# Attention and channel-mix layer: first group's rows moved by themselves, unread products beside the first max tiles, six score banks and a halved closing chain

## What was changed

In item 0, the first group's rows (two heads of each parity) are written to scratch and read back by themselves, in 12 writes of part of the channels; the rest of the rows is written after they have landed. The weights' second part is asked for earlier, the late items of x last, and the statistics of items 4 to 7 move from ahead of the first max tile into steps 3, 4, 7, 8 and 11 of item 0. `keep_warm` goes from 40 to 52 transposes. Beside each of the first 24 max tiles one more product of the same shape is made in the other half of the array, and, where no other product is placed, two more, one in each half; nobody reads them. In the last item, the score tiles from number 40 on go round six banks (three of them the max tiles') in place of three, and the closing chain is worked in two halves of the tokens, each with banks of its own. Semaphore declarations and GpSimd's lines are left out here.

```diff
@@ -76,6 +77,15 @@
     return back
 
 
+DRAIN = 4 * (STEPS - LEAD)
+DRAIN_BANKS = (1, 3, 2, 5, 0, 4)
+
+
+def drain_bank(tile):
+
+    return DRAIN_BANKS[(tile - DRAIN) % len(DRAIN_BANKS)]
+
+
 def rows_of(head, count):
...
+
+            if isinstance(b, int) and b == B - 1 and tile >= DRAIN:
+                n = drain_bank(tile)
+                return sc_ps[:, n, :] if n < 3 else max_ps[:, n - 3, :]
...
+        def write_heads(eng, tensor, src, of, part, heads, signal):
+
+            slots = [a for a, which in enumerate(of) if which == part]
+            step = slots[1] - slots[0] if len(slots) > 1 else 1
+            by_channel = tensor.rearrange("(c a) t -> c a t", a=NPROD)
+            for p in range(2):
+                channels = slice(HALF * p + HD * heads.start, HALF * p + HD * heads.stop)
+                eng.dma_start(by_channel[channels, slots[0]:slots[-1] + 1:step, :],
+                              src[channels, part:part + 1, :].bitcast(fp32).to_broadcast(
+                                  [HD * (heads.stop - heads.start), len(slots), T])).then_inc(signal, 16)
+
...
             sp.dma_start(w_sb[:, 0:W_V, :], weights[:, 0:W_V, :]).then_inc(qk_weights_loaded, 16)
+            sp.dma_start(w_sb[:, W_V:, :], weights[:, W_V:, :]).then_inc(weights_loaded, 16)
             sp.dma_start(x_all[:, 1:EARLY], x[1:EARLY].rearrange("b (j p) c -> p b j c", p=P)).then_inc(x_early_loaded, 16)
-            sp.dma_start(x_all[:, EARLY:], x[EARLY:].rearrange("b (j p) c -> p b j c", p=P)).then_inc(x_late_loaded, 16)
...
-            first, others = slice(0, 2), slice(2, H2)
+            second, last_groups = slice(2, 4), slice(4, H2)
             sp.wait_ge(kr_loaded, 16)
-            load_krel(first, krel_loaded[0])
+            load_krel(FIRST, krel_loaded[0])
             sp.wait_ge(rel_high_ready, 1)
-            write_part(sp, rel_scratch, rel_parts, Q_PARTS, 0, rel_written)
+            write_heads(sp, rel_scratch, rel_parts, Q_PARTS, 0, FIRST, first_rel_written)
             sp.wait_ge(rel_parts_ready, 1)
-            write_part(sp, rel_scratch, rel_parts, Q_PARTS, 1, rel_written)
+            write_heads(sp, rel_scratch, rel_parts, Q_PARTS, 1, FIRST, first_rel_written)
             sp.wait_ge(high_ready[0], 1)
-            write_part(sp, scratch[0], parts[0], Q_PARTS, 0, scratch_written[0])
+            write_heads(sp, scratch[0], parts[0], Q_PARTS, 0, FIRST, first_written[0])
             sp.wait_ge(parts_ready[0], 1)
-            write_part(sp, scratch[0], parts[0], Q_PARTS, 1, scratch_written[0])
-            sp.dma_start(w_sb[:, W_V:, :], weights[:, W_V:, :]).then_inc(weights_loaded, 16)
-            sp.wait_ge(rel_written, 32)
-            load_rows(sp, Q, KREL, rel_scratch, first, qrel_loaded[0])
-            sp.wait_ge(scratch_written[0], 32)
-            load_rows(sp, Q, 0, scratch[0], first, slab_loaded[0])
-            sp.wait_ge(scratch_written[1], 32)
+            write_heads(sp, scratch[0], parts[0], Q_PARTS, 1, FIRST, first_written[0])
+            sp.wait_ge(first_rel_written, 64)
+            load_rows(sp, Q, KREL, rel_scratch, FIRST, qrel_loaded[0])
+            sp.wait_ge(first_written[0], 64)
+            load_rows(sp, Q, 0, scratch[0], FIRST, slab_loaded[0])
+            sp.wait_ge(slab_loaded[0], 64)
+            for part in range(2):
+                write_heads(sp, rel_scratch, rel_parts, Q_PARTS, part, OTHERS, other_rel_written)
+            for part in range(2):
+                write_heads(sp, scratch[0], parts[0], Q_PARTS, part, OTHERS, others_written[0])
+            load_krel(second, krel_loaded[1])
+            sp.wait_ge(other_rel_written, 64)
+            load_rows(sp, Q, KREL, rel_scratch, second, qrel_loaded[1])
+            for n in range(2):
+                sp.wait_ge(others_written[n], 64)
             load_slab(1)
-            load_krel(others, krel_loaded[1])
-            load_rows(sp, Q, KREL, rel_scratch, others, qrel_loaded[1])
+            load_krel(last_groups, krel_loaded[2])
+            load_rows(sp, Q, KREL, rel_scratch, last_groups, qrel_loaded[2])
+            load_m(0, 0)
             load_slab(2)
             load_slab(3)
-            load_m(0, 0)
+            sp.dma_start(x_all[:, EARLY:], x[EARLY:].rearrange("b (j p) c -> p b j c", p=P)).then_inc(x_late_loaded, 16)
...
-            sp.wait_ge(y_stored, 16 * B)
+            for h in range(2):
+                sp.wait_ge(tail_y_ready, h + 1)
+                blocks = slice(2 * h, 2 * h + 2)
+                sp.dma_start(out[B - 1].rearrange("(j p) c -> p j c", p=P)[:, blocks], y_sb[:, blocks]).then_inc(y_stored, 16)
+            sp.wait_ge(y_stored, 16 * (B + 1))
...
+                tile = 4 * s + i
+                if not isinstance(b, int) or b < B - 1 or tile < DRAIN:
+                    free = n - since_bank(tile) + 1
+                    if positive(free):
+                        pe.wait_ge(probs_ready, free)
+                elif tile >= DRAIN + len(DRAIN_BANKS):
+                    pe.wait_ge(probs_ready, n - len(DRAIN_BANKS) + 1)
+                elif drain_bank(tile) < 3:
+                    last = max(t for t in range(DRAIN) if bank(t) == drain_bank(tile))
+                    pe.wait_ge(probs_ready, b * 4 * STEPS + last + 1)
+                else:
+                    last = max(t for t in range(4 * STEPS) if bank(t) == drain_bank(tile) - 3)
+                    pe.wait_ge(rows_maxed, b * 4 * STEPS + last + 1)
                 head = 4 * g + SCORE_HEADS[i]
                 part = rows_of(head, KROWS)
-                nc.tensor.matmul(sc_ps[:, bank(4 * s + i), :], K[part, head // 2, kt * P:(kt + 1) * P], Q[part, head // 2, :],
+                nc.tensor.matmul(score_ps(tile, b), K[part, head // 2, kt * P:(kt + 1) * P], Q[part, head // 2, :],
...
+            def unread(tile, parity):
+
+                g, i = tile // 16, tile % 16 // 4
+                pair = 2 * g + MAX_HEADS[tile % 4] // 2
+                part = slice(HALF * parity, HALF * parity + KMAX)
+                nc.tensor.matmul((av_ps[:, :], sc_ps[:, 2, :])[parity], Q[part, pair, i * P:(i + 1) * P], K[part, pair, :], start=True, stop=True)
+
+            def beside(tile):
+
+                unread(tile, 1 - MAX_HEADS[tile % 4] % 2)
+
+            def both_halves(tile):
+                unread(tile, MAX_HEADS[tile % 4] % 2)
+                unread(tile, 1 - MAX_HEADS[tile % 4] % 2)
+
...
-            keep_warm(40)
+            keep_warm(52)
             pe.wait_ge(parts_ready[1], 1)
             pe.wait_ge(rel_full_ready, 1)
             pe.wait_ge(weights_loaded, 16)
-            between = {2: "v", 6: "r", 10: "kf", 16: "m0", 20: "kv"}
+            between = {2: "v", 5: "r", 8: "kf", 13: "kv", 16: "m0"}
             for t in range(4 * LEAD):
                 max_tile_of(t, 0)
+                beside(t)
+                if t not in between:
+                    both_halves(t)
                 if t in between:
                     use(between[t], 0)
...
-            for name in ("o3", "onT", "out"):
-                use(name, B - 1)
+            halves = [slice(2 * h, 2 * h + 2) for h in range(2)]
+            for h, blocks in enumerate(halves):
+                pe.wait_ge(tail_raw_ready, h + 1)
+                for n, j in enumerate(range(TB)[blocks]):
+                    last = nc.tensor.transpose(max_ps[:, h, n * P:(n + 1) * P], o_raw[:, j * P:(j + 1) * P], idf[:, :])
+                last.then_inc(tail_made, 1)
+            pe.wait_ge(o_n_ready, 3)
+            for h, blocks in enumerate(halves):
+                pe.wait_ge(tail_n_ready, h + 1)
+                for n, j in enumerate(range(TB)[blocks]):
+                    last = nc.tensor.transpose(sc_ps[:, h, n * P:(n + 1) * P], o_n[:, j, :], idf[:, :])
+                last.then_inc(tail_onT_made, 1)
+            for h, (blocks, of) in enumerate(zip(halves, (max_ps[:, 2, :], sc_ps[:, 2, :]))):
+                pe.wait_ge(tail_oT_ready, h + 1)
+                for n, j in enumerate(range(TB)[blocks]):
+                    last = nc.tensor.matmul(of[:, n * P:(n + 1) * P], oT[:, j * P:(j + 1) * P], w_sb[:, W_O, :],
+                                            start=True, stop=True)
+                last.then_inc(tail_out_made, 1)
...
-                write_part(act, scratch[1], parts[1], K_PARTS, part, scratch_written[1])
+                write_heads(act, scratch[1], parts[1], K_PARTS, part, FIRST, first_written[1])
             read_out("xnT", 0)
-            act.wait_ge(scratch_written[1], 32)
-            load_rows(act, K, 0, scratch[1], slice(0, 2), slab_loaded[0])
-            for name in ("v", "r", "kf", "m0", "kv"):
+            act.wait_ge(first_written[1], 64)
+            load_rows(act, K, 0, scratch[1], FIRST, slab_loaded[0])
+            act.wait_ge(slab_loaded[0], 64)
+            for part in range(2):
+                write_heads(act, scratch[1], parts[1], K_PARTS, part, OTHERS, others_written[1])
+            for name in ("v", "r", "kf", "kv", "m0"):
```

(126 more changed lines are left out.)

## The computation

```python
xn = layernorm(x) * ln_g + ln_b          # for the attention; the channel mix has its own use of it
q, k, v = split(xn @ w_qkv + b_qkv)
rel_bias = relative_sinusoidal(t) @ w_rel          # one bias by (query - key) and head
attn = softmax(q @ k.T * scale + rel_bias[i - j])
out = (attn @ v) @ w_out + b_out
xk, xr = mixes of xn with xn of the token before
ffn = sigmoid(xr @ W_r.T) * (relu(xk @ W_k.T) ** 2 @ W_v.T)
y = x + out + ffn
```

## Where the time went without the edit

| | |
|---|---|
| time, median of 3 runs | 460.35 us (457.63 to 461.05) |
| profiled execution: time, span | 460.65 us, 458.4 us |
| TensorE (PE) busy | 425.4 us (93%) |
| VectorE (DVE) busy | 357.8 us (78%), of it 322.0 in 512 row maxima of 684 ns |
| ScalarE (ACT) busy | 329.7 us (72%), of it 276.4 in 512 exponentials of 604 ns |
| GpSimd (POOL) busy | 182.5 us (40%) |
| chain that ended last | PE 83%, DVE 9%, DMA 3%, issue 2%, ACT 2% |

### One profiled run, no edit

How to read it: one execution, slowest core, us unless ns; L and a number is a source line. 1 busy time by engine, 2 the same in 40 slices (tenths; PEclk the granted TensorE clock), 3 DMA queues, 4 the chain that set the end, 5 groups by cost and what they waited for, 6 DMA issues and landing times.

```text
span 458.4 us, 9575 instructions
## 1 busy us (share of the span) xinstructions
PE 425.4 (93%) x2566; PEld 184.1 (40%) x2566; DVE 357.8 (78%) x688; ACT 329.7 (72%) x644; POOL 182.5 (40%) x303
## 2 busy tenths in 40 slices
PE   5578999999999999999999999999999999988984
PEld 3444433344434434443434333443444443423322
DVE  6846688888888798889888888879888888889511
ACT  2110587778878888788778888888878877877771
POOL 3536235425715453444615571545344461231000
PEclk9955599999999999999999999999999999999995
DMA  8970024113422153212611342215321261111000
GB/s 228 310 196 4 0 83 163 47 44 114 143 93 83 61 181 122 82 59 76 206 59 61 109 146 96 81 61 182 121 82 59 76 205 58 62 52 51 3 23 23
DMA packets 32508, 44.75 MB, mean 98 GB/s; under 512 B 5409, under 2 KB 12961, under 8 KB 32491
## 3 DMA queue, kind: packets, MB, share of 16 engines
q1 hardware_dynamic: 31667, 43.43, 29.5%
q10 hardware_dynamic: 824, 1.12, 0.7%
HBM read 20.12 MB, written 23.04 MB: 94 GB/s over the span
## 4 chain that ended last, share of the span: by engine, by line
PE 83%; DVE 9%; DMA 3%; issue 2%; ACT 2%; SPq 0%; ACTq 0%; DVEq 0%
PE max_ps L558 31%; PE av_ps L584 28%; PE sh_ps L489 9%; PE sc_ps L572 6%; DVE maxima L806 6%; PE sh_ps L496 5%; PE sh_ps L484 3%; PE sh_ps L532 2%; DMA scratch<-parts_k 1%; ACT probs L646 1%; DMA K<-scratch 1%; DVE stats L761 1%; DMA x_all<-x 1%; DMA o_scratch<-o_raw 1%; DVE xn_tok L795 1%
## 5 line engine op out<-in xcount | busy, mean ns | idle before, releaser
L806 DVE TENSOR_REDUCE maxima<-max_ps 128x1 f32<-128x512 f32 x512 | 322.0, 684 | 67.2 <-PE max_ps L558 66.2
L646 ACT ACTIVATE probs<-sc_ps 128x512 f32<-128x512 f32 x512 | 276.4, 604 | 63.1 <-PE sc_ps L572 60.9
L558 PE MATMUL max_ps<-K,Q 48*128 48x512 f32 x512 | 196.4, 466 | 13.5 <-DVE maxima L806 7.8
L572 PE MATMUL sc_ps<-Q,K 50*128 50x512 f32 x512 | 191.4, 454 | 1.0 <-ACT probs L646 0.9
L558 PEld LDWEIGHTS max_ps<-K,Q 48*128 48x128 f32 x512 | 85.9, 191 | 143.1 <-DVE maxima L806 122.2
L584 PE MATMUL av_ps<-probs,V 128*32 128x512 f32 x1024 | 138.1, 611 | 0.7 <-ACT probs L646 0.7
L572 PEld LDWEIGHTS sc_ps<-Q,K 50*128 50x128 f32 x512 | 84.0, 186 | 11.4 <-ACT probs L646 7.8
L939 POOL TENSOR_TENSOR V<-v_stage,row_sb 128x32 f32<-128x32 f32 x128 | 27.9, 253 | 68.8 <-PE av_ps L584 51.2
L584 PEld LDWEIGHTS av_ps<-probs,V 128*32 128x32 f32 x1024 | 20.4, 108 | 34.2 <-ACT probs L646 25.8
L893 POOL TENSOR_SCALAR res<-res_next 128x512 f32<-128x512 f32 x8 | 5.0, 621 | 51.9 <-issue 51.9
L657 ACT COPY o_raw<-av_ps 128x512 f32<-128x512 f32 x32 | 18.8, 588 | 9.3 <-PE av_ps L584 5.7
(11 more groups left out here) (81 smaller groups left out, 336.6 us busy)
## 6 DMA issues: line engine op xcount, KB each, us to landing
o_scratch<-o_raw SPq DMA_DIRECT2D x28, 256.0 KB, 2.1
Q<-scratch SPq DMA_DIRECT2D x64, 96.0 KB
K<-scratch SPq DMA_DIRECT2D x62, 96.0 KB
scratch<-parts_q SPq DMA_DIRECT2D x8, 512.0 KB, 2.7
scratch<-parts_k SPq DMA_DIRECT2D x7, 512.0 KB, 2.7
scratch<-parts_q SPq DMA_DIRECT2D x8, 256.0 KB, 2.9
out<-y_sb SPq DMA_DIRECT2D x8, 256.0 KB, 2.4
scratch<-parts_k SPq DMA_DIRECT2D x7, 256.0 KB, 3.0
```

Of the source, the lines that this page charges most:

```text
L558: nc.tensor.matmul(max_ps[:, bank(tile), :], Q[part, head // 2, i * P:(i + 1) * P], K[part, head // 2, :], start=True, stop=True).then_inc ...
L572: nc.tensor.matmul(sc_ps[:, bank(4 * s + i), :], K[part, head // 2, kt * P:(kt + 1) * P], Q[part, head // 2, :], start=True, stop=True).th ...
L646: nc.scalar.activation(probs[:, (4 * s + i) % RING, :], sc_ps[:, bank(4 * s + i), :], ACT.Exp, scale=SCALE).then_inc(probs_ready, 1)
L806: nc.vector.tensor_reduce(maxima[:, g % 2, 0, hg % 2, 0, col:col + 1].bitcast(fp32), max_ps[:, bank(tile), :], AX.X, ALU.max, negate=True) ...
```

## A guess before measuring

The prediction took VectorE's 24 row maxima to set the opening's pace if the unread products hold TensorE's clock. Its terms, -3 - 4.5 - 1 + 2.5 - 2.5 = -8.5 us from 460.35, gave about 452 us, range 446 to 460.

## Timing with the edit

The edit saved 3.2% of the run time.

The changed kernel took 448.28 us (median of 4 runs, 444.01 to 457.49) against 459.99 us before (4 runs): 11.7 us less by the medians. The ratio is 0.9679, 95% interval 0.9606 to 0.9752, which is 14.8 us of 459.99; it is taken from two of the four runs (444.01 and 445.81 us) and leaves out the other two (450.76 and 457.49 us, mean granted clock 0.989 and 0.966), in which TensorE's clock was low for longer. The profiled execution has a span of 444.0 us against 458.4 us, 14.4 us less, at a mean clock of 0.996 against 0.950.

What follows compares the result with a forecast made beforehand.

Steps and rivals of the forecast that it cites:

- the first steps of item 0: Opening steps of item 0, which still ran at the lower clock: about 1 us more off.
- the first max tile: Opening: a quarter of k's rows lands sooner, though more transfers are issued one after another; 3 us off.
- The stretch from the first max to the first score tile: Opening: unread products hold the clock, VectorE's row maxima set the pace; 24.95 us becomes 20.5, 4.5 us off.
- The statistics moved into item 0's steps: Item 0's steps: five pieces of statistics come in, VectorE's slack takes up only part; 2.5 us on.
- The end: Closing chain of 9.2 us: halves overlap about 2 us, six banks about 0.5 in the steps ahead; 2.5 off.
- The reason I gave for the clock: Opening: clock at 0.50 because one half of the array worked; steady steps with both halves run at 1.00.
- The way to a slower time that I named: Opening: if the clock falls, 24 max tiles take 38 us, 13 more; about 468 us, chance of slower 0.10.

## Afterwards

### Why the direction was right and the size too small

The main cause of the gain is TensorE's granted clock in the opening. With the unread products it stayed at 1.00 where it was 0.50 from 24 to 57 us before. With them taken out of the changed kernel it fell to 0.50 at about 25 us, and the time was 453.63 us (ratio to the kernel before 0.9859) in place of 448.28 (0.9679): 8.3 us by the ratios, 5.4 by the medians. In the profiles the exponential that opens step 11 of item 0 starts 12.07 us sooner than in the kernel before with the products and 4.23 sooner without. The mean granted clock was 0.954 to 0.970 in all four runs without them; in the three kernels that have the earlier rows and the products it was 0.985 to 1.000 in eleven of twelve runs. The twelfth, the changed kernel's run of 457.49 us, had 0.966; no trace shows what happened in it.

The forecast was 452 us, 8.5 us less than before; measured were 11.7 us by the medians, 14.8 by the ratio, which is about 445 us and below the 446 that I had given as the lowest, and 14.4 by the spans of the two profiles. What failed is the size of terms of the sum: the first steps of item 0 above all, then the first max tile, and a clock at the end that the sum had no term for. Term by term:

- The first max tile sooner, 3 us estimated: 4.77 measured (24.79 to 20.02 us; 3.9 to 4.3 in three other traces with the same early rows). The write of k's rows went from 5.32 to 2.61 us and the load behind it ended at 19.67 us; the added issues cost less than I allowed. The size was off, the mechanism right.
- The stretch from the first max to the first score tile, 4.5 us estimated: 4.05 measured (22.39 to 18.34; 21.50 without the products). This was luck: I took a later group of score tiles, at 49.74 us, for the first one, which starts at 47.18, and so expected 24.95 to become 20.5 us; both were over 2 us too long.
- The first steps of item 0, about 1 us estimated: 3.4 measured. This is the term that failed most. The forecast had no row for it. The clock was 0.50 until about 57 us, through all of steps 0 and 1, and from the first exponential of step 0 to that of step 3 it took 13.03 us before and 9.63 after.
- The statistics moved into item 0's steps, 2.5 us estimated as a loss: 3.48 measured, in two parts. Where they met no fall of the clock (all unread products in one half of the array), steps 3 to 14 lost 1.97 us, so VectorE's slack took up a little more than I had allowed. In the changed kernel the clock was also down to 0.50 from 79 to 82 us, behind a wait of TensorE of 1.09 us for VectorE, and steps 11 to 14 lost 3.00 us in place of 1.50; this fall the forecast did not have. Cutting the last piece of the statistics in four did not help: 4.47 us were lost over the steps, with VectorE busy 14.73 of 15 us, as the four blocks took 6.0 us of it and the one block 1.67.
- The end, 2.5 us estimated (2 for the halves, 0.5 for the six banks): 5.33 in the two profiles, but 2.71 of that is the clock in the one execution of the kernel before that was profiled (its old chain took 9.22 us at 0.50, 8.03 in another kernel with the same end, and 6.51 at 1.00 when six banks alone were added). The rest, 2.62, is the change's. The two parts were off in opposite directions: the halves shortened the chain by 1.25 us at the same clock, and the six banks gained 1.05 in the steps ahead. Timed by themselves, the halves gave a ratio of 0.9964 and the six banks 0.9974 (within its interval of no effect), 1.65 and 1.2 us of 459.66. The sum of the estimate agrees with this within the noise.

The reason I gave for the clock, that both halves of the array have to work, was wrong. With the same number of products in one half only, the clock stayed at 1.00 and the time was 448.03 us. The halves matter for the price: products of opposite halves start together, and pairs of them follow each other after about 0.23 us at 1.00. That made the opening 1.8 us shorter by the first exponential, of which 0.4 was left at the end of the span; the times do not show it. The Trainium skill, "TensorEngine Tiling (Array Packing)", section "Key Properties", says that different tiles of the array can load and multiply in parallel; the common starts in these traces agree.

The way to a slower time that I named (four products per tile take 1.6 us if the clock falls, 468 us) was also mispriced: added to the kernel before, where the clock had already fallen, a max tile and its three products took about 0.85 us at 0.50, the clock came back at about 37.7 us, and the time was 456.52 us, ratio 0.9919. By my own terms (-3 + 13 + 2.5 - 2.5) its sum would have been 470 us, not 468.

The remaining 0.3 us of the spans' 14.4 lie between the first score tile and its exponential. What the profiles give to the change itself, 9.07 us up to step 14 and 2.62 at the end, adds up to 11.7 us. That lies within the interval of the ratio's 14.8 us (11.4 to 18.1), which is taken from the two shortest of the changed kernel's four runs; that the medians say 11.7 too, with all four, is no further proof. Why the ratio is higher is left open.

### What to carry to other kernels

Where a stretch shows a busy TensorE at a granted clock of 0.50 and another engine could go faster, idle places can be filled with products nobody reads, on banks that are free. In this kernel it was cheaper to put half of them in the part of the array that the real product leaves free, and it paid to bring the stretch's first product forward so that the clock had not fallen when it started. Each of the two alone gave less: the earlier rows and the new end without the products took 453.63 us, of whose 6.0 us the end by itself is about 2.9 (1.65 and 1.2), and the products on a late start took 456.52 us in place of 459.66. Before moving work out of an idle stretch into the steady steps, look at the busy share of the engine that takes it, at what its neighbour's clock does when it waits, and, before cutting such work into pieces, at what GpSimd runs beside them.

### What the hardware showed that I had not expected

- Without the added products TensorE was busy 7.64 of 8 us from 28 to 36 us, with single products 48 rows deep between other work, and 8.00 of 8 us from 42 to 50 us, and its clock stayed at 0.50; here a busy share near 1 was no sign that the clock would rise. With products added beside them in the kernel before, it rose to 1.00 while they ran (at about 37.7 us).
- A wait of 1.1 us was followed by a fall of the clock in one execution (1.09 us of idle, then 0.50 from 79 to 82 us) and not in another (1.10 us). The same program up to the last av had 0.59 in one execution and 1.00 in another in the two us around it. The Trainium skill, "TensorE: Matmul & The Clock Gate", section "What's actually happening", says that the chip's look at TensorE's activity does not start anew with a kernel, so that the moment of a change differs from run to run; that the moment differs, these rows show, and the reason for it they do not. A gain read from one profile near such a fall can be the clock's: here 2.71 of 5.33 us.
- Small VectorE instructions of 0.15 to 0.20 us took 0.48 to 1.01 us in five places where a GpSimd instruction ran beside them, and ended 0.02 to 0.03 us after it (60.55 + 1.27 = 61.82 us for GpSimd's, 60.84 + 1.01 = 61.85 for VectorE's). Three others that started beside a GpSimd instruction were not longer; what held the five is not shown.
